# First attention of a two-layer kernel: score banks evicted two at a time, V's products moved to the banks of the V sums

## The chip, the cores and the metric

The kernel runs as one program on all 8 cores of one Trainium2 chip. Each core computes 128 of the 1024 output tokens and nothing is exchanged between cores. The metric is the device time of the slowest core, in microseconds (us).

## The reference, cut to what matters

```python
def _L0_attn_ref(x, Wq, Wk, Wv, Wo):           # B, T, C = 2, 512, 256; 16 heads of 16
    q, k, v = (proj(Wq), proj(Wk), proj(Wv))
    scores = jnp.einsum('bhqd,bhkd->bhqk', q, k) * scale
    w = jnp.where(causal, jax.nn.relu(scores - ATTN_THRESHOLD), 0.0)   # ATTN_THRESHOLD = -0.1
    w = w / (jnp.sum(w, axis=-1, keepdims=True) + EPS)
    out = jnp.einsum('bhqk,bhkd->bhqd', w, v)
    ...
x = _layernorm(x + _L0_attn_ref(x, ...))
x = _layernorm(x + _L0_ffn_ref(x, ...))        # Hadamard transforms around a gated FFN, 256 -> 1024 -> 256
x = _layernorm(x + _L1_attn_ref(x, ...))       # 32 query heads, 8 key heads of 64, window of 64, softmax
x = _layernorm(x + _L1_ffn_ref(x, ...))        # gated FFN, 256 -> 1024 -> 256
```

There is no softmax in the first attention: a score becomes a weight by adding 0.1 and a ReLU, and the sums over the keys are divided out after the product with V.

## The kernel before

A core holds a window of 512 keys (`TT` = 4 tiles of 128) and 192 active tokens (`NA`: its own 128 and the 64 before them, which the second layer's window needs). Every engine goes through the same list of steps (`STEPS`, from `program_steps()`) and issues its own part of each step, in that order; semaphores alone tie the engines together. PSUM has 8 banks. `claim` on TensorE hands out banks 0 to 5 in turn (the ring, `RING` = 6) or a bank that the caller names, and makes TensorE wait until the last reader of that bank has emptied it (`emptied_[bank]`). An engine that reads a bank waits for `full[bank]` (`filled`, `take`).

In the first attention the 16 heads lie in two groups of 8 (`m` = 0, 1). One block of scores is `scores0(m, kb)`: the scores of 8 heads for one tile of 128 keys. TensorE claims four banks for it, one for each 32-row group `g` (two heads each), and all four claims stand ahead of the first product. In a bank lie 2 x 192 columns (2 x 128 for `kb` = 3, the core's own tile, where a product with the identity first lays the causal mask down, L386). The four groups' products (L392) run side by side on TensorE, in two passes each. ScalarE then evicts the banks of `g` = 0 and 2 (ReLU with a bias, L700) and VectorE those of `g` = 1 and 3 (add and max, L839), one operation for each bank, into the weights `wt`. `pv0(m, kb)` multiplies V by the weights (L409) and sums over the four key tiles in bank 7 for `m` = 0 and bank 6 for `m` = 1. GpSimd masks the block `kb` = 2 (L1022) between 12 operations of an unrelated tree of sums.

The steps of this stage follow one another as: `qk0`, `scores0(0,2)`, `v0(0)`, `scores0(0,3)`, `v0(1)`, `scores0(0,0)`, `scores0(0,1)`, `pv0(0,0)`, `scores0(1,2)`, `pv0(0,1)`, `scores0(1,3)`, `pv0(0,2)`, `scores0(1,0)`, `pv0(0,3)`, `seed`, `scores0(1,1)`, `pv0(1,0)`, `turn0(0)`, and on to the output product, the first normalisation and the FFN. `v0(0)` and `v0(1)` are the products for V (L374); each claims one bank of the ring, and ScalarE (L691) and VectorE (L826) copy them out. `turn0` turns the sums back into rows (L422, VectorE L847 to L849).

The ring goes on through the FFN and up to the second layer's attention. There `warm` (L344, products of zeros) claims one bank, `xt(2, 1)` and `xt(2, 0)` (L456) claim two each for the transposes of the normalised rows, which ScalarE (L721) and VectorE (L877) copy out, and after that `attn1` names its banks: `q1(0)` (L513) takes bank 4 and `k1(0)` (L526) bank 0. Counted through `STEPS`, the four transposes of `xt(2, ...)` are in banks 1, 2, 3 and 4.

Of the kernel before, what the change touches and what calls it, by code (L numbers as in the profile page):

```python
# [19 lines left out]
ALU = mybir.AluOpType  # L20
ACT = mybir.ActivationFunctionType
# [11 lines left out]
NA = HALO + OWN  # L33
# [113 lines left out]
def post_ln_two_layers(nc, dram, out):  # L147
    with ExitStack() as ctx:
# [137 lines left out]
        fills, reads = [0] * 8, [0] * 8  # L286
        ring_at = [0]
# [24 lines left out]

        def load_wait(eng, name):
            eng.wait_ge(loaded[name], 16)
# [7 lines left out]
        def _(pe):  # L322
            def claim(key, bank=None, readers=1):

                if bank is None:
                    bank = ring_banks[0][ring_at[0] % len(ring_banks[0])]
                    ring_at[0] += 1
                if fills[bank]:
                    pe.wait_ge(emptied_[bank], reads[bank])
                assert bank >= 4 or not scores_own_banks  # L330
                fills[bank] += 1
                reads[bank] += readers
                job[key] = (bank, fills[bank], reads[bank])
                return ps[:, bank, :], full[bank]

# [30 lines left out]
            def v0(half_):  # L366
# [3 lines left out]
                o, done = claim(("v0", half_))  # L370
# [7 lines left out]
            def scores0(m, kb):  # L378

                banks = [claim(("scores0", m, kb, g)) for g in range(4)]  # L380
# [14 lines left out]
            def pv0(m, kb):  # L395
# [7 lines left out]
                emptied(pe, ("scores0", m, kb, 2), ("scores0", m, kb, 3))  # L403
# [259 lines left out]
        def _(act):  # L663
# [30 lines left out]
            def scores0(m, kb):  # L694
# [3 lines left out]
                for g in (0, 2):  # L698
                    o, done = take(act, ("scores0", m, kb, g))
                    nc.scalar.activation(wt[:, m, kb, g, :, NA - n:NA],  # L700
                                         o[:, 0:2 * n].rearrange("p (a q) -> p a q", a=2),
                                         ACT.Relu, bias=bias0[:]).then_inc(done, 1)
# [101 lines left out]
        def _(dve):  # L804
# [30 lines left out]
            def scores0(m, kb):  # L835
                n = NA if kb < TT - 1 else OWN
                for g in (1, 3):
                    o, done = take(dve, ("scores0", m, kb, g))
                    nc.vector.tensor_scalar(wt[:, m, kb, g, :, NA - n:NA],  # L839
                                            o[:, 0:2 * n].rearrange("p (a q) -> p a q", a=2), -ATTN_THRESHOLD, 0.0,  # L840
                                            ALU.add, ALU.max).then_inc(done, 1)
# [158 lines left out]
        def _(pool):  # L1000
# [13 lines left out]
            def scores0(m, kb):  # L1014
# [5 lines left out]
                emptied(pool, *[("scores0", m, kb, g) for g in range(4)])  # L1020
# [152 lines left out]
```

## Time and profile before

| | |
|---|---|
| median of 3 runs | 131.21 us (130.86 to 132.6) |
| the profiled execution | 130.91 us |
| its span, slowest core (core 0) | 129.1 us (127.6 to 129.1 over the cores) |
| around the span | 1.81 us |
| TensorE busy | 113.3 us, 88% of the span |
| VectorE, ScalarE, GpSimd busy | 62.8, 55.9 and 41.3 us (49%, 43%, 32%) |
| mean granted TensorE clock, core 0 | 0.979 |
| chain of work that ended last | TensorE 49%, VectorE 23%, issue 17%, ScalarE 7% |
| of it the score products L392 | 5% |
| granted clock and TensorE busy, 19 to 31 us | 1.00; 10.15 of 12 us |

The span is the time from the first to the last instruction of the slowest core. Busy shares are means over stages with different limits; the first attention lies between about 12 and 33 us. PE is TensorE's matmul and PEld its weight load, DVE is VectorE, ACT is ScalarE, POOL is GpSimd. Matmul ends are modelled.

### The profile page before, as it was taken

What the parts mean: (1) busy time and instruction counts of PE and PEld (TensorE: products, weight loads), DVE (VectorE), ACT (ScalarE), POOL (GpSimd) and SP (SyncE); (2) the same over time, 40 slices, a digit from 0 to 9 for tenths busy, and PEclk for the clock granted to TensorE, in tenths of its full rate; (3) what the DMA queues carried; (4) which work ended last, traced back from release to release, by engine and by line L of the source; (5) the groups of instructions that cost most, each with busy time, mean ns of one, the idle gap of its engine ahead of it and who ended that gap; (6) DMA issues with size and microseconds to landing.
All of it is one profiled execution on the core that took longest, in us unless ns stands there. A gap on an engine that the chain in (4) does not pass through costs nothing.

```text
span 129.1 us, 2683 instructions; the slowest of 8 cores (127.6 to 129.1 us)
## 1 busy us (share of the span) xinstructions
PE 113.3 (88%) x1023; PEld 82.6 (64%) x1023; DVE 62.8 (49%) x164; ACT 55.9 (43%) x156; POOL 41.3 (32%) x49
## 2 busy tenths in 40 slices
PE   6999996989887999999679989799999879689960
PEld 2454653435543889999379948558777768379940
DVE  5012445448146121214825976999999820412231
ACT  3003535563426263125023212697989983331200
POOL 0000499999006333000303497434623000100001
PEclk9999999999999999999967999999999999999996
DMA  2999999999999920000000000000000000000001
GB/s 60 261 277 292 324 330 358 301 355 332 340 317 378 320 127 5 5 0 0 0 0 0 5 0 0 0 5 3 5 0 5 3 0 0 3 5 0 0 0 41
DMA packets 2461, 14.38 MB, mean 111 GB/s; under 512 B 272, under 2 KB 528, under 8 KB 1296
## 3 DMA queue, kind: packets, MB, share of 16 engines
q1 hardware_dynamic: 2304, 13.69, 32.8%
q10 hardware_dynamic: 144, 0.52, 1.4%
q8 instruction: 8, 0.13, 0.4%
q14 instruction: 5, 0.04, 0.1%
HBM read 14.08 MB, written 0.13 MB: 110 GB/s over the span
## 4 chain that ended last, share of the span: by engine, by line
PE 49%; DVE 23%; issue 17%; ACT 7%; POOL 1%; POOLq 0%; DVEq 0%; ACTq 0%
PE psum L487 8%; PE psum L392 5%; PE psum L344 5%; ACT probs L771 4%; PE psum L499 3%; PE psum L513 3%; DVE minus_max L962 3%; PE psum L374 3%; PE psum L409 3%; PE psum L613 3%; PE psum L361 3%; DVE rope_parts_q L907 3%; DVE scores_masked L957 2%; DVE weights_t L839 2%; PE psum L526 2%
## 5 line engine op out<-in xcount | busy, mean ns | idle before, releaser
L1028 POOL TENSOR_TENSOR ln_rstd<-ln_var_eps,minus_half 128x1 f32<-128x1 f32 x6 | 3.3, 552 | 45.7 <-DVE ln_var_eps L861 45.7
L771 ACT ACTIVATE probs<-scores_masked,minus_max_scaled,rms_inverse_q 128x128 f32<-128x128 f32 x32 | 15.4, 485 | 1.3 <-DVE minus_max_scaled L965 1.3
L1011 POOL TENSOR_TENSOR down_tree<-down_tree 128x512 f32<-128x512 f32 x12 | 14.9, 1271 | 0.1
L487 PEld LDWEIGHTS psum<-x_t_hadamard,ug 128*128 128x128 f32 x64 | 10.8, 190 | 1.2 <-issue 0.9
L487 PE MATMUL psum<-x_t_hadamard,ug 128*128 128x192 f32 x64 | 11.5, 326 | 0.0
L1061 POOL TENSOR_TENSOR rms_inverse_q<-sums_q,minus_half 128x4 f32<-128x4 f32 x8 | 8.2, 1020 | 9.6 <-DVE sums_q L951 8.6
L839 DVE TENSOR_SCALAR weights_t<-psum 128x384 f32<-128x384 f32 (+1 forms) x16 | 7.6, 520 | 7.2 <-PE psum L392 7.0
L700 ACT ACTIVATE weights_t<-psum,minus_threshold 128x384 f32<-128x384 f32 (+1 forms) x16 | 8.0, 551 | 7.1 <-PE psum L392 7.1
L513 PE MATMUL psum<-x_t_layer,w_q 128*128 128x128 f32 x64 | 9.9, 303 | 0.9 <-DVE sums_q L951 0.5
L890 DVE SCALAR_TENSOR_TENSOR hidden<-psum,later_constants,silu_gate 128x192 f32<-128x192 f32 x8 | 3.3, 418 | 13.7 <-ACT silu_gate L748 13.7
L344 PE MATMUL psum<-zeros 128*128 128x512 bf16 x31 | 8.8, 441 | 1.0 <-DVE zeros L983 1.0
L513 PEld LDWEIGHTS psum<-x_t_layer,w_q 128*128 128x128 f32 x64 | 8.6, 208 | 1.4 <-issue 0.7
L392 PE MATMUL psum<-q_t_by_parity,k_t 32*128 32x384 f32 (+1 forms) x64 | 7.0, 504 | 1.8 <-DVE weights_t L839 1.7
L487 PEld LDWEIGHTS psum<-x_t_layer,ug 128*128 128x128 f32 x64 | 8.0, 192 | 0.9 <-ACT x_t_layer L721 0.6
L487 PE MATMUL psum<-x_t_layer,ug 128*128 128x128 f32 x64 | 8.2, 276 | 0.4 <-ACT x_t_layer L721 0.4
L748 ACT ACTIVATE silu_gate<-psum,later_constants 128x192 f32<-128x192 f32 x8 | 3.4, 421 | 11.8 <-PE psum L487 11.6
L613 PE MATMUL psum<-w_out,out_t 128*128 128x256 f32 x32 | 8.3, 392 | 0.0
L499 PE MATMUL psum<-down_folded,hidden 128*128 128x256 f32 x32 | 7.9, 379 | 0.0
L1022 POOL TENSOR_TENSOR weights_t<-weights_t,early_constants 128x512 f32<-128x512 f32 x2 | 2.5, 1266 | 13.9 <-ACT weights_t L700 13.9
L344 PEld LDWEIGHTS psum<-zeros 128*128 128x128 bf16 x31 | 3.3, 111 | 5.4 <-issue 2.1
L907 DVE TENSOR_TENSOR rope_parts_q<-psum,cos_sin_q 128x512 f32<-128x512 f32 x8 | 5.5, 684 | 2.7 <-ACT squares_q L754 2.7
L409 PE MATMUL psum<-weights_t,v_and_ones 128*32 128x192 f32 (+1 forms) x128 | 6.4, 319 | 0.0
(119 smaller groups left out, 212.9 us busy)
## 6 DMA issues: line engine op xcount, KB each, us to landing
ug<-in_ug SPq DMA_DIRECT2D x2, 1024.0 KB, 15.9
w_q<-in_w_q SPq DMA_DIRECT2D x2, 1024.0 KB, 23.7
w_out<-in_wout SPq DMA_DIRECT2D x1, 2048.0 KB, 30.2
ug<-in_ug SPq DMA_DIRECT2D x1, 2048.0 KB, 13.3
down_tree<-in_down SPq DMA_DIRECT2D x1, 1024.0 KB, 12.0
w_kv<-in_w_kv SPq DMA_DIRECT2D x1, 1024.0 KB, 19.1
down<-in_down SPq DMA_DIRECT2D x1, 1024.0 KB, 31.8
x_t_and_w_qk<-in_first ACTq DMA_DIRECT2D x1, 512.0 KB, 6.9
```

Source lines behind the costliest of these rows:

```text
L344: mm = nc.tensor.matmul(o, zeros[:], zeros[:].rearrange("p (a n) -> p a n", a=1).to_broadcast([P, 4, P]), start=True, stop=True)
L392: nc.tensor.matmul(o[:, 0:2 * n], k0t[r, m, kb * P:(kb + 1) * P], q0t[r, m, :, NA - n:NA], start=kb < TT - 1, stop=True, skip_group_check= ...
L409: mm = nc.tensor.matmul(o[32 * h4:32 * h4 + 32, i * NA + a0:(i + 1) * NA], vaug[:, kb, 2 * HG * m + HG * i + h4, :], wt[:, m, kb, 2 * i + ...
L487: mm = nc.tensor.matmul(o[:, (1 - u) * wide:(2 - u) * wide], ug[:, kb, n, u, :], x[:, kb, a0:NA], start=kb == 0, stop=kb == KB - 1)
L499: mm = nc.tensor.matmul(o[:, 0:C], hid[:, i, w * HALO:w * HALO + P], dn[:, i, :], start=False, stop=i == NI - 1, skip_group_check=True)
L513: mm = nc.tensor.matmul(o[:, z * OWN:(z + 1) * OWN], w_q1[:, u, kb, z, :], x2[:, kb, HALO:NA], start=kb == 0, stop=kb == KB - 1)
L613: mm = nc.tensor.matmul(o[:, 0:C], a1[:, v % 2, b * n + g, :], wout[:, 2 * u + b, :], start=False, stop=u == NU - 1 and b == 1, skip_group ...
L771: e = nc.scalar.activation(pr[:, u % 2, r, :], sm[:, u % 2, r, :], ACT.Exp, bias=negr[:, u % 2, r:r + 1], scale=rq[:, u % 3, r:r + 1], acc ...
L839: nc.vector.tensor_scalar(wt[:, m, kb, g, :, NA - n:NA], o[:, 0:2 * n].rearrange("p (a q) -> p a q", a=2), -ATTN_THRESHOLD, 0.0, ALU.add, ...
L907: nc.vector.tensor_tensor(parts.rearrange("p a z t -> p a (z t)"), o.rearrange("p (a t) -> p a t", a=1).to_broadcast([P, 2, 2 * n]), table ...
L1011: nc.gpsimd.tensor_tensor(o[:, :, z, :, cols], a[:, :, 0, :, cols], a[:, :, 1, :, cols], ALU.subtract if z else ALU.add).then_inc(tree_don ...
L1061: nc.gpsimd.tensor_tensor(rq[:, u % 3, :], ss_q[:, u % 2, :], half[:, 0:4], ALU.pow).then_inc(rq_done, 1)
```

## The change

ScalarE now evicts the banks of `g` = 0 and 1 in one operation that reads two neighbouring banks (128 x 768 elements, or 128 x 512 for `kb` = 3), and VectorE those of `g` = 2 and 3. `claim_pair` takes two neighbouring banks of the ring at a time, so the ring serves pairs (0,1), (2,3) and (4,5); the pair is emptied by one reader, counted on the first bank's semaphore, and `read_with` keeps that wait for whoever claims the second bank alone later. An evicting engine waits for both banks (`take_pair`). V's products take bank 7 and bank 6 instead of two turns of the ring. GpSimd and `pv0` wait for the two evictions of a block by their new keys. Counted through `STEPS`, every bank that the ring hands out after the first attention moves by two: the transposes of `xt(2, ...)` come to lie in banks 5, 0, 1 and 2, and `warm` ahead of them in bank 4.

```diff
--- before.py
+++ after.py
@@ -284,6 +284,7 @@
 
         job = {}
         fills, reads = [0] * 8, [0] * 8
+        read_with = {}
         ring_at = [0]
         ring_banks = [tuple(range(RING))]
         ln_no = {}
@@ -310,6 +311,12 @@
             bank = job[key][0]
             return ps[:, bank, :], emptied_[bank]
 
+        def take_pair(eng, key):
+            filled(eng, key)
+            filled(eng, key + ("second",))
+            bank = job[key][0]
+            return ps[:, bank:bank + 2, :], emptied_[bank]
+
         def load_wait(eng, name):
             eng.wait_ge(loaded[name], 16)
 
@@ -327,11 +334,31 @@
                     ring_at[0] += 1
                 if fills[bank]:
                     pe.wait_ge(emptied_[bank], reads[bank])
+                if bank in read_with:
+                    pe.wait_ge(*read_with.pop(bank))
                 assert bank >= 4 or not scores_own_banks
                 fills[bank] += 1
                 reads[bank] += readers
                 job[key] = (bank, fills[bank], reads[bank])
                 return ps[:, bank, :], full[bank]
+
+            def claim_pair(key):
+
+                bank = ring_banks[0][ring_at[0] % len(ring_banks[0])]
+                ring_at[0] += 2
+                assert bank % 2 == 0
+                read_with.pop(bank + 1, None)
+                if fills[bank]:
+                    pe.wait_ge(emptied_[bank], reads[bank])
+                if fills[bank + 1] and reads[bank + 1]:
+                    pe.wait_ge(emptied_[bank + 1], reads[bank + 1])
+                for b in (bank, bank + 1):
+                    fills[b] += 1
+                reads[bank] += 1
+                read_with[bank + 1] = (emptied_[bank], reads[bank])
+                job[key] = (bank, fills[bank], reads[bank])
+                job[key + ("second",)] = (bank + 1, fills[bank + 1], None)
+                return [(ps[:, b, :], full[b]) for b in (bank, bank + 1)]
 
             acc = {}
             scores_own_banks = []
@@ -367,7 +394,7 @@
 
                 if half_ == 0:
                     load_wait(pe, "w_vo")
-                o, done = claim(("v0", half_))
+                o, done = claim(("v0", half_), 7 - half_)
                 for t2 in range(2):
                     t = 2 * half_ + t2
                     for kb in range(KB):
@@ -377,7 +404,7 @@
 
             def scores0(m, kb):
 
-                banks = [claim(("scores0", m, kb, g)) for g in range(4)]
+                banks = claim_pair(("scores0", m, kb, 0)) + claim_pair(("scores0", m, kb, 2))
                 n = NA if kb < TT - 1 else OWN
                 if kb == TT - 1:
                     if m == 0:
@@ -400,7 +427,7 @@
                         emptied(pe, ("v0", 0), ("v0", 1))
                         pe.wait_ge(ones_set, 1)
                 o, done = acc["pv0", m]
-                emptied(pe, ("scores0", m, kb, 2), ("scores0", m, kb, 3))
+                emptied(pe, ("scores0", m, kb, 0), ("scores0", m, kb, 2))
                 if kb == TT - 2:
                     pe.wait_ge(masked, m + 1)
                 a0 = HALO if kb == TT - 1 else 0
@@ -695,11 +722,10 @@
                 if m == 0 and kb == TT - 2:
                     act.wait_ge(bias_set, 1)
                 n = NA if kb < TT - 1 else OWN
-                for g in (0, 2):
-                    o, done = take(act, ("scores0", m, kb, g))
-                    nc.scalar.activation(wt[:, m, kb, g, :, NA - n:NA],
-                                         o[:, 0:2 * n].rearrange("p (a q) -> p a q", a=2),
-                                         ACT.Relu, bias=bias0[:]).then_inc(done, 1)
+                o, done = take_pair(act, ("scores0", m, kb, 0))
+                nc.scalar.activation(wt[:, m, kb, 0:2, :, NA - n:NA],
+                                     o[:, :, 0:2 * n].rearrange("p g (a q) -> p g a q", a=2),
+                                     ACT.Relu, bias=bias0[:]).then_inc(done, 1)
 
             def pv0(m, kb):
                 if kb == TT - 1:
@@ -834,11 +860,10 @@
 
             def scores0(m, kb):
                 n = NA if kb < TT - 1 else OWN
-                for g in (1, 3):
-                    o, done = take(dve, ("scores0", m, kb, g))
-                    nc.vector.tensor_scalar(wt[:, m, kb, g, :, NA - n:NA],
-                                            o[:, 0:2 * n].rearrange("p (a q) -> p a q", a=2), -ATTN_THRESHOLD, 0.0,
-                                            ALU.add, ALU.max).then_inc(done, 1)
+                o, done = take_pair(dve, ("scores0", m, kb, 2))
+                nc.vector.tensor_scalar(wt[:, m, kb, 2:4, :, NA - n:NA],
+                                        o[:, :, 0:2 * n].rearrange("p g (a q) -> p g a q", a=2), -ATTN_THRESHOLD, 0.0,
+                                        ALU.add, ALU.max).then_inc(done, 1)
 
             def turn0(kb):
 
@@ -1017,7 +1042,7 @@
                     return
                 if m == 0:
                     load_wait(pool, "early")
-                emptied(pool, *[("scores0", m, kb, g) for g in range(4)])
+                emptied(pool, *[("scores0", m, kb, g) for g in (0, 2)])
                 w = wt[:, m, kb, :, :, 0:HALO].rearrange("p g a q -> p (g a) q")
                 nc.gpsimd.tensor_tensor(w, w, tri_halo.rearrange("p (a q) -> p a q", a=1).to_broadcast([P, 8, HALO]),
                                         ALU.mult).then_inc(masked, 1)
```

## Rows read from the trace of the kernel before

**Rows 1.** Waits, core 0, 12 to 60 us: who waited for whom, total, times, longest

```profile
PE psum L392 <- DVE weights_t L839: 1.7, 3, 1.0
```

**Rows 2.** Timeline, score blocks: start us, us, engine line op out<-in xcount [idle before <-releaser]

```profile
18.25 0.93 PE L392 MATMUL psum<-q_t_by_parity,k_t 32*128 32x384 f32 x8
...
19.19 1.05 ACT L700 ACTIVATE weights_t<-psum,minus_threshold 128x384 f32<-128x384 f32 x2 [1.94 <-PE psum L392]
19.23 1.02 DVE L839 TENSOR_SCALAR weights_t<-psum 128x384 f32<-128x384 f32 x2
...
20.15 0.93 PE L392 MATMUL psum<-q_t_by_parity,k_t 32*128 32x384 f32 x8 [0.98 <-DVE weights_t L839]
...
21.07 1.05 ACT L700 ACTIVATE weights_t<-psum,minus_threshold 128x384 f32<-128x384 f32 x2 [0.82 <-PE psum L392]
21.11 1.02 DVE L839 TENSOR_SCALAR weights_t<-psum 128x384 f32<-128x384 f32 x2 [0.85 <-PE psum L392]
...
22.20 0.93 PE L392 MATMUL psum<-q_t_by_parity,k_t 32*128 32x384 f32 x8 [0.34 <-DVE weights_t L839]
...
23.16 1.02 DVE L839 TENSOR_SCALAR weights_t<-psum 128x384 f32<-128x384 f32 x2 [1.03 <-PE psum L392]
...
23.96 0.60 PE L386 MATMUL psum<-own_keys_masked,eye_bf 128*128 128x256 bf16 x4
...
24.48 0.71 PE L392 MATMUL psum<-q_t_by_parity,k_t 32*128 32x256 f32 x8
...
25.21 0.84 ACT L700 ACTIVATE weights_t<-psum,minus_threshold 128x256 f32<-128x256 f32 x2 [1.04 <-PE psum L392]
...
26.11 0.93 PE L392 MATMUL psum<-q_t_by_parity,k_t 32*128 32x384 f32 x8
...
27.98 0.93 PE L392 MATMUL psum<-q_t_by_parity,k_t 32*128 32x384 f32 x8 [0.38 <-DVE weights_t L839]
```

**Rows 3.** Chain that ended last, in order of time: start us, us, what

```profile
21.11 1.03 DVE weights_t L839 x2
22.14 0.06 issue
```

**Rows 4.** Windows: stretch, its length, busy us of each engine, granted clock, DMA

```profile
12.00:19.00 7.00, 7.00 (x46) 4.20 (x44) 3.05 (x6) 3.09 (x7) 4.22 (x4) 1.00 1.01 322
```

**Rows 5.** Groups by shape: busy us, mean ns of one, idle before (last row: 66 to 100 us)

```profile
L700 ACT ACTIVATE weights_t<-psum,minus_threshold 128x384 f32<-128x384 f32 x12 | 6.3, 578 | 5.6 <-PE psum L392 5.6
L839 DVE TENSOR_SCALAR weights_t<-psum 128x384 f32<-128x384 f32 x12 | 6.1, 553 | 4.1 <-PE psum L392 4.0
...
L700 ACT ACTIVATE weights_t<-psum,minus_threshold 128x256 f32<-128x256 f32 x4 | 1.7, 471 | 1.5 <-PE psum L392 1.5
...
L907 DVE TENSOR_TENSOR rope_parts_k<-psum,cos_sin_k 128x768 f32<-128x768 f32 x2 | 1.9, 948 | 1.0 <-ACT squares_k L759 1.0
```

**Rows 6.** Timeline, the evictions of the first block, scores0(0,2)

```profile
13.45 1.02 DVE L839 TENSOR_SCALAR weights_t<-psum 128x384 f32<-128x384 f32 x2 [0.19 <-PE psum L392]
13.46 1.06 ACT L700 ACTIVATE weights_t<-psum,minus_threshold 128x384 f32<-128x384 f32 x2 [0.86 <-PE psum L392]
```

**Rows 7.** Timeline, VectorE's first operation of turn0(0)

```profile
30.32 0.17 DVE L847 TENSOR_SCALAR row_sums<-psum 128x16 f32<-128x16 f32 x1 [0.36 <-PE psum L422]
```

**Rows 8.** Timeline, from xt(2, 1) to q1(0)

```profile
64.87 0.28 DVE L877 COPY x_t_layer<-psum 128x128 f32<-128x128 f32 x1
...
65.01 0.34 PE L456 MATMUL psum<-early_constants,x_rows 64*128 64x64 f32 x2 [0.30 <-DVE x_rows L865]
...
65.38 0.23 DVE L877 COPY x_t_layer<-psum 128x64 f32<-128x64 f32 x1 [0.23 <-PE psum L456]
...
65.75 2.04 PE L513 MATMUL psum<-x_t_layer,w_q 128*128 128x128 f32 x8 [0.41 <-DVE x_t_layer L877]
```

**Rows 9.** Windows, core 0, TensorE alone: stretch, length, PE busy, granted clock, DMA

```profile
66.00:67.00 1.00, 1.00 (x6) 0.50 0.00 0
```

**Rows 10.** Cores: span and mean granted TensorE clock

```profile
core 5: 128.4 us, clock 0.992
```

## The prediction

> **What bounds the kernel now.** The change touches one stage, so I read that stage, not the busy shares. The view of waits comes first: in the first attention TensorE waited for no one but VectorE's evictions, 1.7 us in three places [rows 1]. Then the timeline of the score blocks, where the reader should follow one block to the next [rows 2]. Between the starts of blocks lie 1.90, 2.05, 1.76, 2.15 and 1.87 us (18.25, 20.15, 22.20, 23.96, 26.11, 27.98), 9.73 in all. One such step is a loop: products start; 0.92 later (20.15 to 21.07) ScalarE begins and 0.04 after it VectorE; the first of each engine's two operations ends; a little later the next block's products start. With six banks in the ring and four to a block, the next block takes two of this one's banks, and counted through the steps these are those of g = 0 and 1 each time: each engine's first eviction holds TensorE, not its second. In the rows: VectorE's first operation of 19.23 takes 0.55 (mean of the shape [rows 5]) and ends at 19.78, the products start at 20.15, 0.37 later, while its second still runs to 20.25. One row speaks otherwise: the chain puts both of VectorE's operations ahead of the block of 22.20, with only 0.06 us behind them [rows 3]; that is the second rival. From the start of this stage to 19 us TensorE has no gap at all [rows 4], so nothing that V's banks could free is waited for there. After the stage, the chain runs on TensorE almost without a break to the end of the FFN, so a shift of the last score block shifts the whole rest.
>
> **The change part by part.** *V's products in banks 7 and 6.* Both banks are free then, and TensorE has no gap around V's products [rows 4]: 0. *Fewer operations.* 32 evictions become 16. That is busy time, not yet path.
>
> *The pair operation.* No row shows ScalarE on 768 elements. Its price per element is (578 - 471) / 128 = 0.836 ns [rows 5], so 768 cost 578 + 384 x 0.836 = 899 ns, 512 cost 471 + 256 x 0.836 = 685. Below it can hardly go, as that is the bare slope; above, the two operations of today take 1.05 [rows 2]. I take 0.90 and 0.69, the slope being the nearer row, since VectorE does 768 elements from PSUM in 0.948 [rows 5], next to its own slope and not to two operations. The Trainium skill, page "ScalarE: Activation LUTs", section "What ACT_TABLE_LOAD costs", gives an ACTIVATE with a pointer bias about 280 ns + 0.833 ns an element, 920 ns here; by that the sum below would grow by 0.1 us, and the page's 600 ns for today's 384 elements stand against 578 in the rows.
>
> *When TensorE is let go.* With three pairs in the ring and two pairs to a block, a block's second pair is always the first pair of the block before, ScalarE's. Both pairs are claimed ahead of the first product, so every block now waits for the *whole* of ScalarE's pair (0.90 after its start) where it waited for VectorE's first operation (0.04 + 0.55 = 0.59): +0.31. Two small terms move with it. ScalarE has a second `full` to wait for; in the one block where it has a further wait today, it starts 0.01 behind VectorE instead of 0.04 ahead [rows 2, 6], and the second bank fills up to 0.04 later: I add 0.08 (bounds 0.04 to 0.12). And the delay from the eviction's end to the products: 0.37 now (19.78 to 20.15), 0.25 ahead of the masked block, whose waits for q and k stand behind its first products (23.16 + 0.55 = 23.71 to 23.96), and 0.14 for q1(0), where the deciding wait comes last (65.38 + 0.23 = 65.61 to 65.75 [rows 8]). The pairs leave fewer waits behind the deciding one, so I take 0.20, bounds 0.14 and 0.37.
>
> The five steps afterwards: 0.94 + 0.08 + 0.90 + 0.20 = 2.12 for the first (19.19 - 18.25 = 0.94); 0.92 + 0.08 + 0.90 + 0.20 = 2.10 for the second, third and fifth; for the fourth, mask 0.52 (23.96 to 24.48) + 0.73 (to 25.21) + 0.08 + 0.69 + 0.20 = 2.22. Sum 10.64 against 9.73: **+0.9 us**. Bounds: the pair at 1.05 adds 0.8, the delay at 0.37 adds 0.85, at 0.14 takes 0.3, the start +-0.2.
>
> *What covers the other waits.* VectorE's pair starts some 0.1 later than its first operation today and takes 0.95 against 1.02: it ends where it ended, 1.98 after the last block's start; VectorE's next work, `turn0(0)`, comes 2.34 after that start (30.32 - 27.98 [rows 2, 7]), so it stays free. A block's first pair is VectorE's of two blocks ago, long empty. Without that cover, VectorE's 0.95 would count and not ScalarE's 0.90. `pv0` stands behind the next block in TensorE's order, so it finds its weights. GpSimd gets its first mask input as before and its second while it still works at its tree.
>
> *The ring moved by two.* `q1(0)` claims bank 4, in which the last transpose of `xt(2, 0)` lies, and so it waits today for VectorE's copy of it, 65.61, though it reads only what `xt(2, 1)` left [rows 8]. Afterwards that transpose is in bank 2 and bank 4 holds the long finished warm products; the last wait is the copy that ends at 64.87 + 0.28 = 65.15. With 0.14 behind it or the transposes' own end (65.35) the products start at 65.3 to 65.4 instead of 65.75. `k1(0)` needs the later copies, but follows a full `q1(0)`. All of the second attention hangs on these two: **-0.4 us** (0 to -0.45). Other moved banks are read out long before they are claimed.
>
> Together 129.1 + 0.9 - 0.4 = 129.6 of span, + 1.81 around it = 131.4 against 130.91 for the profiled execution. That one lies 0.30 below the median, so **131.7 us**.
>
> **The rivals.** *The pair costs as much as two operations* (or comes out as two): each step then ends at 1.05 and, if the waits too stay as long as now, at 0.37 behind it: 0.9 + 0.8 + 0.85 - 0.4 = +2.1, 133.3, slower than before. For it: ScalarE's operations overlap today (1.05 for two of 0.578), so little is left to save. Against: the slope and VectorE's 0.948. It decides from a pair of about 0.80 us upward; at the 0.90 of the forecast the loss is small.
>
> *The second operations are what holds TensorE.* Then the stage gains what an engine saves: 1.05 - 0.90 = 0.15 in each of five steps, -0.75, with the ring -0.4: 130.1. For: [rows 3]. Against: 20.15, which comes before either second operation has ended.
>
> *The clock.* On core 0 TensorE pauses before 65.75, then runs at a granted 0.50 (1.2 of 2.4 GHz) [rows 9], and its span is the longest; core 5, without that fall, has 128.4 [rows 10]. A pause 0.4 shorter may spare every core the fall: 128.4 + 0.9 - 0.4 + 1.81 + 0.30 = 131.0. For: the pause is the only place before the end where core 0 falls. Against: other cores have the same pause and no fall, so 0.4 need not decide.
>
> *V leaves two turns of the ring to the scores*, so that blocks find free banks and the 1.7 us of [rows 1] vanish: 131.21 - 1.7 - 0.4 = 129.1. Against: V's last claim lies before 18.25, and after it the ring serves scores alone, before and after. The Trainium skill, page "Perfetto Trace Analysis", section "Matmul Optimizations", asks that all eight banks be put to use and speaks for this one; the trace has the stage at V without a gap, and gives it nothing.
>
> **How the numbers follow.** Forecast 0.56, two-operation price 0.18, second operations 0.10, clock 0.12, V's turns 0.04. The range: down to the 130.1 of the second rival, just above it, and up to the 133.3 of the first, less its outermost bounds: 130.3 to 133.1 leaves out some 0.2. About 2% (2.6 us) is what a measurement of this kernel can tell from no change. Faster by more than that is under 128.6: part of the V case, 0.03. Slower, above 133.8: the first rival with the start at its bound and no gain from the ring, 0.07. Within: 0.90.
>
> **What would show it.** Right: one ScalarE operation of about 0.90 and one of VectorE of 0.95 in a block; TensorE waiting for ScalarE's eviction, no longer VectorE's; block starts 2.1 apart; `turn0(0)` 0.9 later against the first block; `q1(0)` starting before VectorE's last copy ends. Wrong: pairs of 1.05 or two operations in their place; blocks closer than 1.9; a granted clock under 1 between 18 and 30 us, where TensorE's busy share falls; or cores whose clock no longer falls at `q1(0)`, which would make the spans speak of the clock and not of the change.

## The result and the profile after

| | before | after |
|---|---|---|
| median of 20 runs each, us | 131.92 | 133.42 |
| ratio | | 1.0101 [1.0061, 1.0141] |
| profiled execution, us (slowest core) | 130.91 (core 0) | 131.74 (core 3) |

The change makes the kernel about 1.3 us slower (0.8 to 1.9). Executions in which one die ran throttled are left out of the ratio, though not of the medians and ranges. The forecast, 131.7 us with 130.3 to 133.1, had the sign and too small a size; 133.42 lies above its range.

The timeline of the score blocks in the kernel after, core 3 (start us, us, engine, line, operation; this answers [rows 2, 7]):

```profile
18.59 0.93 PE L419 MATMUL psum<-q_t_by_parity,k_t 32*128 32x384 f32 x8
...
19.64 0.90 ACT L726 ACTIVATE weights_t<-psum,minus_threshold 128x768 f32<-128x768 f32 x1 [2.09 <-PE psum L419]
19.73 0.96 DVE L864 TENSOR_SCALAR weights_t<-psum 128x768 f32<-128x768 f32 x1 [0.28 <-PE psum L419]
...
20.64 0.93 PE L419 MATMUL psum<-q_t_by_parity,k_t 32*128 32x384 f32 x8 [1.12 <-issue]
21.66 0.90 ACT L726 ACTIVATE weights_t<-psum,minus_threshold 128x768 f32<-128x768 f32 x1 [1.12 <-PE psum L419]
...
22.77 0.93 PE L419 MATMUL psum<-q_t_by_parity,k_t 32*128 32x384 f32 x8 [0.41 <-issue]
...
24.94 0.60 PE L413 MATMUL psum<-own_keys_masked,eye_bf 128*128 128x256 bf16 x4 [0.46 <-ACT weights_t L726]
...
27.09 0.93 PE L419 MATMUL psum<-q_t_by_parity,k_t 32*128 32x384 f32 x8
...
29.22 0.93 PE L419 MATMUL psum<-q_t_by_parity,k_t 32*128 32x384 f32 x8 [0.63 <-issue]
...
31.56 0.17 DVE L872 TENSOR_SCALAR row_sums<-psum 128x16 f32<-128x16 f32 x1 [0.27 <-PE psum L449]
```

The block starts lie 2.05, 2.13, 2.17, 2.15 and 2.13 us apart, 10.63 in all. Each time ScalarE's one operation ends 0.1 to 0.25 us ahead of the next block (19.64 + 0.90 = 20.54 to 20.64; 21.66 + 0.90 = 22.56 to 22.77). The operations by shape, same core, 12 to 33 us (busy us, mean ns of one; this answers [rows 5]):

```profile
L864 DVE TENSOR_SCALAR weights_t<-psum 128x768 f32<-128x768 f32 x6 | 5.7, 958 | 5.1 <-PE psum L419 5.1
...
L726 ACT ACTIVATE weights_t<-psum,minus_threshold 128x768 f32<-128x768 f32 x6 | 5.4, 902 | 6.9 <-PE psum L419 6.9
...
L726 ACT ACTIVATE weights_t<-psum,minus_threshold 128x512 f32<-128x512 f32 x2 | 1.4, 688 | 2.1 <-PE psum L419 2.1
```

It is ScalarE's end that counts and not VectorE's: the block of 20.64 starts ahead of the end of VectorE's operation (19.73 + 0.96 = 20.69).

The view of waits hides who holds TensorE ahead of the full blocks (12 to 60 us, core 3). Where [rows 1] has VectorE, it now names nobody, since the last 0.1 to 0.25 us ahead of each block belong to no engine:

```profile
PE psum L419 <- issue: 2.2, 3, 1.1
```

In the kernel before, the stage differs from core to core, and core 0 of [rows 2] is one of its longer ones. The same stretch of core 1, which had no fall of the clock:

```profile
18.66 0.93 PE L392 MATMUL psum<-q_t_by_parity,k_t 32*128 32x384 f32 x8
...
20.56 0.93 PE L392 MATMUL psum<-q_t_by_parity,k_t 32*128 32x384 f32 x8 [0.98 <-DVE weights_t L839]
...
22.44 0.93 PE L392 MATMUL psum<-q_t_by_parity,k_t 32*128 32x384 f32 x8 [0.16 <-issue]
...
24.19 0.60 PE L386 MATMUL psum<-own_keys_masked,eye_bf 128*128 128x256 bf16 x4
...
26.27 0.93 PE L392 MATMUL psum<-q_t_by_parity,k_t 32*128 32x384 f32 x8
...
28.16 0.93 PE L392 MATMUL psum<-q_t_by_parity,k_t 32*128 32x384 f32 x8 [0.38 <-DVE weights_t L839]
...
30.49 0.17 DVE L847 TENSOR_SCALAR row_sums<-psum 128x16 f32<-128x16 f32 x1 [0.36 <-PE psum L422]
```

From first to last block these are 9.50 us where [rows 2] has 9.73: core 0 took 2.05 instead of 1.88 us for its second step and 2.15 instead of 2.08 for its fourth. What makes such steps late is not shown. From the first full block to the row sums five of the eight cores before take 11.84 to 11.90 us, core 7 12.01, core 0 12.08 and core 2 12.64; after, all eight take 12.96 or 12.97. So the stage grew by 1.13 us where no step came late before, and by 0.96 in the mean of the eight.

`q1(0)` after, core 3 (this answers [rows 8]):

```profile
65.52 0.44 PE L483 MATMUL psum<-early_constants,x_rows 128*128 128x128 f32 x2 [1.25 <-DVE x_rows L890]
...
66.25 0.33 PE L483 MATMUL psum<-early_constants,x_rows 64*128 64x64 f32 x2 [0.30 <-DVE x_rows L890]
66.51 1.89 PE L540 MATMUL psum<-x_t_layer,w_q 128*128 128x128 f32 x8
...
66.62 0.23 DVE L902 COPY x_t_layer<-psum 128x64 f32<-128x64 f32 x1 [0.23 <-PE psum L483]
```

It now starts ahead of VectorE's last copy, 0.26 us after the last transposes where it was 0.74 (65.01 to 65.75): 0.48 us won. That leaves +0.65 us for a core with neither a late step nor a fall of the clock: core 1 before ends 127.7 - 18.66 = 109.0 us after its first full block, core 1 after 128.0 - 18.30 = 109.7. The rest of the 1.3 us must lie with what sets the slowest core. Spans and mean granted TensorE clock after (this answers [rows 10]):

```profile
core 1: 128.0 us, clock 0.996
...
core 3: 130.0 us, clock 0.980
...
core 7: 129.5 us, clock 0.987
```

And the windows of core 0 after (stretch, its length, TensorE busy, granted clock, DMA; this answers [rows 9]):

```profile
66.00:67.00 1.00, 0.91 (x6) 0.82 0.00 0
67.00:68.00 1.00, 1.00 (x7) 0.50 0.00 0
68.00:70.00 2.00, 2.00 (x8) 0.50 0.00 0
...
82.00:86.00 4.00, 3.53 (x45) 1.00 0.02 4
```

Cores 0 and 3 run at 0.50, 1.2 of 2.4 GHz, from `q1(0)` on; core 7 does so later, in the second attention:

```profile
82.00:84.00 2.00, 2.00 (x24) 0.59 0.03 8
84.00:86.00 2.00, 2.00 (x6) 0.55 0.00 0
```

### The profile page after: what moved, and what is told of

The parts are those of the page before. It is cut to its first block, busy times and chain, and to the rows that moved or that the text cites. A ratio compares the mean times of both kernels' runs of the same rounds, so it can differ in the third digit from the quotient of the medians.

```text
span 130.0 us, 2677 instructions; the slowest of 8 cores (127.6 to 130.0 us)
## 1 busy us (share of the span) xinstructions
PE 113.6 (87%) x1023; PEld 82.8 (64%) x1023; DVE 61.4 (47%) x156; ACT 54.7 (42%) x148; POOL 41.2 (32%) x49
## 4 chain that ended last, share of the span: by engine, by line
PE 49%; DVE 21%; issue 18%; ACT 8%; POOL 1%; POOLq 0%; DVEq 0%; ACTq 0%
PE psum L514 8%; PE psum L371 5%; PE psum L419 5%; ACT probs L797 4%; PE psum L436 3%; PE psum L526 3%; DVE minus_max L987 3%; PE psum L540 3%; PE psum L401 3%; PE psum L640 3%; PE psum L388 3%; DVE rope_parts_q L932 3%; DVE scores_masked L982 2%; PE psum L553 2%; DVE ln_stats L884 1%
## 5 line engine op out<-in xcount | busy, mean ns | idle before, releaser
L864 DVE TENSOR_SCALAR weights_t<-psum 128x768 f32<-128x768 f32 (+1 forms) x8 | 7.1, 891 | 8.8 <-PE psum L419 8.8
L726 ACT ACTIVATE weights_t<-psum,minus_threshold 128x768 f32<-128x768 f32 (+1 forms) x8 | 6.8, 848 | 9.0 <-PE psum L419 9.0
L371 PE MATMUL psum<-zeros 128*128 128x512 bf16 x31 | 9.3, 462 | 1.0 <-DVE zeros L1008 1.0
```

The costliest lines, as they stand in the source:

```text
L371: mm = nc.tensor.matmul(o, zeros[:], zeros[:].rearrange("p (a n) -> p a n", a=1).to_broadcast([P, 4, P]), start=True, stop=True)
L864: nc.vector.tensor_scalar(wt[:, m, kb, 2:4, :, NA - n:NA], o[:, :, 0:2 * n].rearrange("p g (a q) -> p g a q", a=2), -ATTN_THRESHOLD, 0.0, ...
```

## The experiments

Theory: the stage costs what the prediction says, since the whole of ScalarE's pair holds the next block; what the result has beyond that is the clock of the slowest core. Rivals: the merged operations cost something of their own, or the whole 1.3 us lies in the stage and what hangs on it. In this table the first three columns are us after the start of the first full block, `scores0(0,0)`, read from cores without a fall of the clock or a late step; the last column holds all runs.

| | row sums | `q1(0)` | end | device us, median (range) |
|---|---|---|---|---|
| before | 11.84 | 47.27 | 109.05 | 131.92 (130.66 to 145.28) |
| after | 12.97 | 47.92 | 109.70 | 133.42 (131.67 to 144.94) |
| e1 V's banks alone | 11.84 | 46.80 | 108.6 | 131.56 (129.92 to 144.14) |
| e2 pairs, ring moved back | 13.4 | 48.8 | 110.6 | 133.41 (130.93 to 144.9) |
| e3 pairs, engines swapped | 13.27 | 48.2 | 110.0 | 133.99 (132.62 to 145.09) |
| e4 e1, waits ahead | 11.35 | 46.31 | 108.06 | 130.33 (128.57 to 142.57) |
| e5 e1, new share, single | 13.92 | 48.87 | 110.68 | 132.17 (131.45 to 146.33) |
| e6 pairs, waits ahead | 12.84 | 47.79 | 109.59 | 133.14 (131.56 to 145.16) |
| e7 pairs, 9 zeros | 12.97 | 47.92 | 109.70 | 130.72 (130.44 to 131.47) |
| e8 before, 9 zeros | 11.84 | 47.28 | 109.04 | 130.08 (129.80 to 130.39) |
| e9 e1, 9 zeros | 11.84 | 46.80 | 108.6 | 129.70 (129.00 to 129.85) |
| e10 e4, 9 zeros | 11.35 | 46.31 | 108.1 | 129.12 (128.89 to 130.34) |
| e11 e7, late claim | 12.30 | 47.26 | 109.1 | 130.89 (130.5 to 146.27) |
| e12 e9, late claim | 11.68 | 46.63 | 108.4 | 130.15 (129.87 to 131.74) |
| e13 e7, late, mask whole | 12.12 | 47.07 | 108.85 | 129.99 (129.75 to 130.12) |
| e14 e9, late, mask whole | 11.08 | 46.03 | 107.81 | 129.73 (129.67 to 130.16) |
| e15 e14, waits ahead | 11.08 | 46.03 | 107.81 | 129.33 (128.75 to 129.85) |

One check runs down the table: from the row sums to the end it is 97.2 us where the ring stands as before (109.05 - 11.84; e8, e2) and 96.7 wherever it is moved by two. The moved ring is worth 0.47 to 0.48 us, with pairs or without.

**e1**, the kernel before with V's banks alone:

```diff
-                o, done = claim(("v0", half_))
+                o, done = claim(("v0", half_), 7 - half_)
```

> The kernel before with V's products alone moved to banks 7 and 6; eight single evictions a block stay. Theory R (the wait for ScalarE's whole pair costs, the moved ring gains): score blocks start as far apart as before (1.88 where VectorE's first operation decides), q1(0) starts right behind the transposes of xt(2, 0), 0.1 us before VectorE's copy of it begins instead of 0.37 behind its start, so 0.4 to 0.5 us less on every core: ratio 0.996 to 0.997. Rival V (V's turns of the ring are what the blocks wait for): waits of the blocks on VectorE go from 1.7 to near 0 and the time falls by over 1.5 us, ratio under 0.99.

Row sums as before; `q1(0)` 0.47 earlier; ratio 0.994 [0.989, 0.9989]. Half of the change is a small gain, and V's free turns give the score blocks nothing.

**e2**, the changed kernel with the ring moved back from `turn0(0)` on:

```diff
+                if kb == 0:
+                    ring_at[0] += 2
```

> The changed kernel with the ring moved on by two banks ahead of turn0(0), so that every later bank is the one of before. Theory R: the loss of the score blocks alone, without the gain: blocks 2.05 to 2.17 apart, from the first V product's end to turn0(0) 1.1 us longer than on a core of before, q1(0) 0.37 behind the start of VectorE's last copy; about 1.1 us more than before, ratio 1.008 to 1.009, and 0.5 us above the changed kernel. Rival C (what moved the median beyond the forecast is only how many cores lose clock at q1(0), and the blocks cost 0.9): ratio at or below that of the changed kernel, 1.010.

The gain at `q1(0)` goes (it starts 1.47 us after the first transposes, 66.80 to 68.27, as before), but `turn0(0)` now claims a bank that ScalarE is still reading, so the row sums come 0.4 later (core 1):

```profile
31.01 0.90 ACT L728 ACTIVATE weights_t<-psum,minus_threshold 128x768 f32<-128x768 f32 x1 [0.39 <-PE psum L419]
...
32.05 0.76 PE L451 MATMUL psum<-early_constants,out_sums_t 128*128 128x128 f32 x4 [0.35 <-ACT weights_t L728]
```

Six runs gave no ratio: inconclusive as a price.

**e3**, the changed kernel with VectorE on `g` = 0, 1 and ScalarE on `g` = 2, 3:

```diff
-                o, done = take_pair(act, ("scores0", m, kb, 0))
+                o, done = take_pair(act, ("scores0", m, kb, 2))
-                o, done = take_pair(dve, ("scores0", m, kb, 2))
+                o, done = take_pair(dve, ("scores0", m, kb, 0))
```

> The changed kernel with the two engines' pairs exchanged: VectorE evicts g = 0 and 1, ScalarE g = 2 and 3. Theory R: TensorE then waits for VectorE's pair (0.956 instead of 0.90, and it starts about 0.04 later than ScalarE's does now): each of the five steps 0.05 to 0.1 longer, the stage 0.3 to 0.5 longer than in the changed kernel, ratio against before 0.003 above that of the changed kernel. Rival (TensorE waits for both pairs, or for the later of them): no change of the stage, 10.6 us over the five steps.

Core 3 of e3, first full block:

```profile
19.03 0.96 DVE L864 TENSOR_SCALAR weights_t<-psum 128x768 f32<-128x768 f32 x1 [0.19 <-PE psum L419]
19.10 0.90 ACT L726 ACTIVATE weights_t<-psum,minus_threshold 128x768 f32<-128x768 f32 x1 [2.09 <-PE psum L419]
...
20.09 0.93 PE L419 MATMUL psum<-q_t_by_parity,k_t 32*128 32x384 f32 x8 [1.19 <-issue]
```

VectorE's pair is 0.958 - 0.902 = 0.056 us longer, and five steps make 0.28; the stage grew by 0.30. So it is the whole first pair that holds TensorE, whichever engine empties it. Ratio 1.0126 [1.0021, 1.0231].

**e4**, e1 with the wait for q and k ahead of the claims and in the first block of a half only:

```diff
+                if kb == TT - 2:
+                    emptied(pe, ("q0", m), ("k0", m))
...
-                emptied(pe, ("q0", m), ("k0", m))
```

> The kernel of e1 (single evictions, V in banks 7 and 6) with TensorE's waits for q and k taken out of all blocks but the first of each half, where they stand ahead of the claims. Theory L (the delay between the deciding eviction and the products is made of the waits that stand behind it in TensorE's order, about 0.11 for two): the delay falls from 0.36 to 0.15, four of five steps 0.2 shorter, 0.8 us less in the stage, with the ring 1.2 to 1.3 us less than before: ratio 0.990. Rival (the delay is the signal's way and does not depend on the waits): the blocks as in e1, ratio 0.996.

0.49 us of the stage where 0.8 was expected: 0.10 to 0.13 in each of four steps (full blocks come 1.78 and 1.75 us apart where e1 has 1.90 and 1.88), and nothing in the step to the masked block, which in e1 too has this wait behind its first products. Ratio 0.9854 [0.9783, 0.9925]: faster than both kernels.

**e5**, e1 with the new share of the banks, one operation for each:

```diff
-                for g in (0, 2):
+                for g in (0, 1):
...
-                for g in (1, 3):
+                for g in (2, 3):
```

(`pv0` waits for `g` = 1 and 3 accordingly.)

> The kernel before with V's products in banks 7 and 6 and with the new share of the banks (ScalarE g = 0 and 1, VectorE g = 2 and 3), but one operation for each bank, as before. It takes the share of the banks apart from the merged operation. Theory A (the new share is what costs: the two banks that the next block needs now both lie with ScalarE, one behind the other; the merged operation gives some of it back): each of the five steps ends at ScalarE's second operation, 1.05 us after its start where the merged one takes 0.90, so turn0(0)'s row sums come 13.5 to 13.8 us after the first full block (11.84 with the old share, 12.97 in the changed kernel), and the device time is 0.6 to 0.8 us above that of the changed kernel. Rival B (the merged operation is what costs, by reading two banks in one go or by waiting for both to be full): 11.8 to 12.3 us, and the time within 0.3 us of the kernel before.

Core 0 of e5:

```profile
18.09 0.93 PE L392 MATMUL psum<-q_t_by_parity,k_t 32*128 32x384 f32 x8
...
19.03 1.05 ACT L700 ACTIVATE weights_t<-psum,minus_threshold 128x384 f32<-128x384 f32 x2 [1.94 <-PE psum L392]
...
20.44 0.93 PE L392 MATMUL psum<-q_t_by_parity,k_t 32*128 32x384 f32 x8 [1.43 <-ACT weights_t L700]
```

The next block comes 0.36 after ScalarE's *second* operation (19.03 + 1.05 = 20.08), and the row sums 2.08 later than in e1. So the new share of the banks is the loss, and merging gives 0.95 of it back (13.92 - 12.97). Of that 0.15 in each of five steps is the operation itself (1.05 to 0.90); the rest is a shorter delay behind it (0.10 to 0.25 after 0.36), less ScalarE's later start. That the shorter delay comes from `claim_pair`'s fewer waits is likely from e4, but not shown. In device time the expected 0.6 to 0.8 us above the changed kernel did not come (ratio 1.0038 [0.9993, 1.0083]), since here few cores fell to 1.2 GHz (9 of 72 below a mean clock of 0.989, after 78 of 112; in the profiles every core without a fall ahead of its end has 0.990 or more). Why fewer is not shown.

**e6**, the changed kernel with e4's edit.

> The changed kernel with TensorE's wait for q and k placed ahead of the claims of banks and only in the first block of each half, as in e4 on the single evictions, where it took 0.49 us off the stage. Theory A (a fixed 0.1 us per wait instruction that stands behind the deciding one, pairs or not): row sums 12.97 - 0.5 = 12.4 to 12.5 us after the first full block, the slowest core 0.5 us earlier than in the changed kernel, about 0.2 us behind the kernel before on an undisturbed core. Rival B (with pairs the deciding wait is already the last but this one, so that all the delay of 0.2 goes or none): 12.0, or 12.97 unchanged.

0.13 us, less than either theory said: with pairs only two of the steps have this wait behind the deciding one (2.06 instead of 2.13).

**e7** and **e8**, more products of zeros, in the changed kernel and in the kernel before:

```diff
-WARM = (22, 4, 5, 4)
+WARM = (22, 9, 5, 4)
```

> The changed kernel with 9 instead of 4 products of zeros ahead of the second layer's transposes: 1.03 us of products become 2.3 us and reach to the transposes, which come 1.25 us after their end today. Clock theory (about half of the change's loss on the slowest core is a granted clock of 0.50 for 3.4 us, which sets in on some cores after TensorE's pause ahead of q1(0)): no core falls at 66 us, the slowest core stands within 0.5 us of the others at about 127.7 us, and the device time is about 129.6 to 130.2 us (a second fall near 82 us would add 1.4). Rival (the fall at 66 us doesn't come from this pause, or the longer warm products only delay the transposes): the slowest core remains 1.4 us or more above the others, 131.5 us or more.

> The kernel before with the same 9 products of zeros. With e7 it gives the change's price where the clock doesn't fall at q1(0). Clock theory: about 129.0 to 129.5 us, and e7 stands 0.6 to 0.7 us above it, the +1.13 of the score blocks less the 0.48 of q1(0)'s bank, where the runs as they are differ by 1.3 us. Rival (the difference of 1.3 us is all in the score blocks and what hangs on them): e7 stands 1.2 to 1.4 us above it.

The windows of core 0 of e7 at the place shown above for after:

```profile
66.00:67.00 1.00, 0.70 (x5) 1.00 0.00 0
67.00:68.00 1.00, 1.00 (x10) 1.00 0.00 0
68.00:70.00 2.00, 2.00 (x16) 1.00 0.00 0
```

The clock stays at 2.4 GHz here, and `q1(0)` comes no later for the longer products (47.92 in the table). In the 14 executions of both kernels 1 core of 112 has a mean clock below 0.989, and the times spread over 1.0 and 0.6 us. The change then costs 130.72 - 130.08 = 0.64 us, what the undisturbed cores show (+0.65). In the medians the falls cost the kernel before 131.92 - 130.08 = 1.84 us and the kernel after 133.42 - 130.72 = 2.70; these 0.86 are the other part of the 1.50 between the medians. Medians overstate it somewhat, since the times lie in two groups (after: 131.67 to 132.06 and 133.38 to 133.63). In means of the executions that the ratios use (before, with the 64 beside the experiments, 131.58; after 132.91; e7 130.75; e8 130.05) the difference is 1.33, of which 0.70 remain with the clock held. The clock theory's absolute times were too low, by 0.5 to 1.1 us for e7 and 0.6 to 1.1 for e8. The Trainium skill, page "Perfetto Trace Analysis", section "Matmul Optimizations", says that "The matmul engine dynamically scales power based on utilization, so it's important that matmuls execute back-to-back in batches"; these two runs agree, at 1.84 and 2.70 us.

**e9** and **e10**, e1 and e4 with the 9 products of zeros.

> The kernel before with V's products in banks 7 and 6 and with 9 products of zeros ahead of the second layer's transposes (e8 with the change's other half, its ring moved by two, and with no pairs). No clock fall is expected, so small differences count. Theory (V's banks give the score blocks nothing and the moved ring gives q1(0) 0.47 us): row sums 11.84 us after the first full block as in e8, q1(0) 46.8 after it where e8 has 47.3, device time 130.08 - 0.47 = 129.6 us. Rival (with the clock held the pause ahead of q1(0) is hidden by something else, or V's free turns help the scores too): 130.1 us, or under 129.2.

> e9 with TensorE's wait for q and k in the first block of each half alone and ahead of its claims (e4 with 9 products of zeros). Theory (the waits that stand behind the deciding one cost 0.1 us each, in five steps): 0.5 us under e9, 129.1 us, and the version that beats both kernels, by 1.0 us under e8 and 1.6 under e7. Rival (e4's gain over e1 came from fewer falls of the clock): as e9, 129.6 us.

129.70 and 129.12, both as the theory said. e10 has the lowest median of all versions, 0.9852 [0.979, 0.9913] of the kernel before; e4 and e15 cannot be told from it by their ratios (0.9854 and 0.9835).

**e11** and **e12**, e7 and e9 with the second two banks claimed behind the first two products:

```diff
-                banks = claim_pair(("scores0", m, kb, 0)) + claim_pair(("scores0", m, kb, 2))
+                for g2 in (0, 2):
+                    banks = claim_pair(("scores0", m, kb, g2))
```

> The changed kernel with 9 products of zeros, in which TensorE claims a block's second pair only behind the products of its first (g = 0 and 1), not ahead of them. Theory (what costs is that the whole block waits for ScalarE's pair of the block before, which only its second half needs): the products of g = 0 and 1 start without that wait, ScalarE starts earlier, and the stage comes near to what TensorE itself needs, 0.86 for a block's products and 0.86 for the products with V (0.53 more for the mask): row sums 10.8 to 11.9 us after the first full block instead of 12.97, device time 128.7 to 129.7 us. Rival (two of the four row groups at a time take as long as all four, so the products of a block take twice 0.9, or each further wait instruction adds its own delay): row sums 12.9 or later, 130.7 us or more.

> e9 with the same late claim: the banks of g = 2 and 3 are claimed behind the products of g = 0 and 1, with one operation for each bank and the old share of the banks. If the merged operation itself is worth something once its wait is off the path, e11 and e12 show it: theory, TensorE bounds both, so they lie within 0.3 us of each other in the row sums (10.8 to 11.9 us after the first full block) and in time (e12 within 0.3 us of e11). Rival (single operations stay ahead because a bank comes free after 0.58 and not after 0.90): e12 0.5 us or more under e11. Other rival (merged operations win): e12 0.5 us or more above e11.

Neither gained, and e11's row sums fell between the two forecasts. e12 came 0.74 us under e11, as its first rival had it: single operations stay ahead. Core 5 of e11, the masked block ahead of the full ones:

```profile
14.91 0.38 PE L414 MATMUL psum<-own_keys_masked,eye_bf 128*128 128x256 bf16 x2
15.22 0.70 PE L421 MATMUL psum<-q_t_by_parity,k_t 32*128 32x256 f32 x4
15.86 0.39 PE L414 MATMUL psum<-own_keys_masked,eye_bf 128*128 128x256 bf16 x2
16.18 0.70 PE L421 MATMUL psum<-q_t_by_parity,k_t 32*128 32x256 f32 x4
```

Split by the mask, two groups at a time take 0.70 each, as long as all four together (0.71 in after), so this block takes 1.90 us (14.91 to the next products at 16.81) instead of 1.17, once ahead of the first full block and once behind it. That left the question open, so the last three claim the masked block whole.

**e13**, **e14**, **e15**: e11 and e12 so, and e14 with e4's edit.

```diff
-                for g2 in (0, 2):
+                for gs in ((0, 1), (2, 3)) if kb < TT - 1 else ((0, 1, 2, 3),):
```

> e11 with the masked blocks claimed whole again, so only the other six blocks claim their second pair behind the first two products. Theory (the whole-block wait for ScalarE's pair is the price of the change): 0.73 us come back in the masked block ahead of the full ones and about 0.25 in the one among them (it waits for the pair before it), so row sums about 12.0 us after the first full block and a device time of 130.89 - 0.73 - 0.25 = 129.9 us, 0.8 us under e7. Rival (late claims give nothing, e11's shorter stage is only time moved ahead of it): 130.7 us as e7.

> e12 with the masked blocks claimed whole again (single operations). Theory: 130.15 - 0.73 - 0.6 = 128.8 us, row sums about 11.0 us after the first full block, 0.9 us under e9. Against e13 it shows what pairs cost with the wait reduced: theory, a pair still comes free 0.3 to 0.4 us later than a single bank wherever a wait is left (the masked block and the first full block), so e14 lies 0.8 to 1.1 us under e13, of which the q and k products have no part. Rival (the merged operations cost nothing but the whole-block wait): e13 and e14 within 0.3 us.

> e14 with the wait for q and k only in the first block of each half and ahead of its claims, as in e4 and e10: the gains of both if they are of different origin. Theory (in e14 the first two products wait for no eviction, so a wait behind them lies beside other work): within 0.2 us of e14, about 128.7 us. Rival (each wait still costs 0.1 us a block): 0.5 us under e14, 128.3 us.

e13 comes to 129.99 as forecast, 0.73 under e7: part of the price was the claim of banks that the first products don't need. In the row sums single operations keep 12.12 - 11.08 = 1.04 us of advantage, so pairs cost more than the whole-block wait: core 1 of e13 shows where one is left.

```profile
20.41 0.91 PE L421 MATMUL psum<-q_t_by_parity,k_t 32*128 32x384 f32 x4 [0.44 <-ACT weights_t L728]
...
22.05 0.93 PE L421 MATMUL psum<-q_t_by_parity,k_t 32*128 32x384 f32 x8
...
24.25 0.60 PE L414 MATMUL psum<-own_keys_masked,eye_bf 128*128 128x256 bf16 x4 [0.49 <-ACT weights_t L728]
```

In e14 TensorE stands still at neither place (core 0):

```profile
18.44 2.61 PE L394 MATMUL psum<-q_t_by_parity,k_t 32*128 32x384 f32 x16
...
23.54 0.60 PE L387 MATMUL psum<-own_keys_masked,eye_bf 128*128 128x256 bf16 x4
```

But its time is only 0.26 us under e13, where 0.8 to 1.1 was forecast: in each of its executions one or two cores fall to 1.2 GHz, in the profiled one core 5 in the second attention:

```profile
80.00:82.00 2.00, 2.00 (x34) 0.68 0.00 0
82.00:84.00 2.00, 2.00 (x3) 0.50 0.04 8
```

e15 has the row sums of e14, so the wait lies beside other work there, as its theory said. Its median is 0.40 us lower all the same, and the falls differ again. Its three executions without a fall take 128.75 to 128.91 us, where four of e10's six take 128.89 to 129.12; its three with one take 129.75 to 129.85.

## Why the prediction went wrong

**Right.** The pair operations cost 0.902, 0.688 and 0.958 us (0.90, 0.69, 0.95 forecast). The Trainium skill, page "ScalarE: Activation LUTs", section "What ACT_TABLE_LOAD costs", would have ScalarE's larger operation at an estimated 0.920; the rows, 0.02 lower, decide. TensorE waits for the whole of ScalarE's pair (e3, e5, and e13 for what a claim without that wait saves), and the five steps sum to 10.63 against 10.64, partly by luck: single steps are up to 0.07 off either way (2.05 for 2.12, 2.17 for 2.10) and cancel. V's banks gave nothing. ScalarE starts 1.02 us after the products (20.64 to 21.66), as summed; the delay behind the eviction was 0.10 to 0.25 for 0.20.

**Mis-sized: the stage, +0.9, was +1.13** on cores without a late step before (+0.96 in the mean). The sum afterwards was right; the 9.73 taken off was core 0's, with late steps that five other cores have hardly or not at all. [rows 3] is the longer of them, and not the sign of the second rival: where second operations do hold TensorE, in e5, every step is 2.1 to 2.5 us. **The ring, -0.4, was -0.48.** Together +0.65 for +0.5. [rows 1] was read too widely, though nothing hangs on it: the same view has TensorE waiting 0.6 us for ScalarE's copy of the sums and 0.2 for VectorE's `out_rows`, both outside the score blocks.

**Failed: the step from a core to the slowest core**, "129.1 + 0.9 - 0.4 = 129.6 of span". It starts from a core with one fall of the clock and lets that fall stand as a constant; the clock rival spoke only of fewer falls. In fact a core may have none, one or two, and the slowest of eight sets the time. In the profiles the cores with two falls have a mean clock of 0.974, all others 0.978 or more. Of the executions compared, 9 of 14 have after the change a core under 0.978, which sets a span of 131.6 to 131.8 us (the other five: 129.9 to 130.3); of the kernel before it is 30 of the 64 beside the experiments, which doesn't show that they have become more frequent. With the clock held (e7, e8) the forecast's own terms nearly give the difference; without it 0.86 us come on top in the medians, 0.63 in the means.

A fall does not cost a core more after the change. With one at `q1(0)`, core 7 before takes 98.9 us from the row sums to the end instead of 97.2, and core 3 after 98.4 instead of 96.7. Two add 3.1 to 3.3 us in e1 with single operations as in e3 and e6 with pairs (neither before nor after was profiled with a core that has two). But the falls strike other cores. Cores under 0.978 have spans of 130.0 to 130.7 us before and 131.6 to 131.8 after, 1.3 apart in the mean, where the change adds 0.65 to a core's work; cores above 0.989 have 127.6 to 128.7 before and 127.4 to 128.5 after, no longer at all. So after the change the falls take cores that begin the stage later: in the profiles the first full block of a core with two falls starts at 17.8 us in e1 and at 18.6 to 19.1 in e3 and e6. Why they take those is not shown.

**The level.** 131.21, the median of three runs, was 131.92 in twenty. From there the forecast's +0.5 would have given 132.4, still 1 us short: 0.15 of it the two mis-sized terms, 0.86 the falls.

**The rivals.** The price of two operations is refuted (0.902), second operations too (+1.13 where it had -0.75), and V's turns by e1. The rule of all eight banks in the Trainium skill, page "Perfetto Trace Analysis", section "Matmul Optimizations", gave the stage nothing here (row sums at 11.84 us in e1 as before). The clock was the right suspect with the wrong sign.

## What to carry to other kernels

Before merging two evictions, count which bank the producer claims next: merging saves the engine's time, but it lets the first bank go with the last, and handing neighbouring banks to one engine puts both wanted banks behind each other (+2.08 us with single operations, +1.13 merged). Claim a bank as late as the product that fills it, but not where that splits work that runs side by side. Where the slowest of eight cores is the metric and some cores of an execution fall to half clock, first hold the clock with products of zeros, then compare: the times of e7 and e8 spread over 1.0 and 0.6 us and told 0.64 us apart, and most of a gain of 1 us on each core can vanish in one fall on one (e14).

## What the runs showed of the hardware

In this kernel half of a block's row groups take as long as all four when something else stands between the halves (0.70 against 0.71; 0.91 for two groups of 384 columns in e13, 0.93 for four), but nothing is lost when the halves follow each other directly (0.93 for all eight products at 22.05 us in e13). Operations of ScalarE and VectorE that read across two neighbouring banks keep their price per element: 0.836 ns on ScalarE by [rows 5], and (902 - 688) / 256 = 0.836 across two; on VectorE (553 - 420) / 128 = 1.04 before and (958 - 692) / 256 = 1.04 across two. A fall of TensorE's clock in the second attention costs one core about 1.4 us (core 7 of after ends 111.1 us after its first full block, core 1 109.7) and took back most of e14's gain in the stage (0.26 of 1.04 us left against e13).
